# Two PSUM tiles for the sums per item in the second cosine pass, added three groups behind, with two tiles placed in other banks

## The edit

The second tile of sums moves from bank 3 to the upper part of bank 6 and serves both cosine passes; the exponentials leave bank 6 for bank 2. In the second pass the sums are now added three groups behind, as in the first, and TensorE waits for the addition two groups back. Bank 6 also holds the maxima of the edges (`p_max`, columns 0 to 5).

```diff
-        p_exp = ps[:, 6, P:P + 2 * ITEMS].rearrange("p (s j) -> p s j", s=2)
+        p_exp = ps[:, 2, P + 4 * ITEMS:P + 6 * ITEMS].rearrange("p (s j) -> p s j", s=2)
...
-        p_items = {1: [ps[:, 7, 0:ITEMS * ROW], ps[:, 3, 0:ITEMS * ROW]], 2: [ps[:, 7, 0:ITEMS * ROW]]}
+        p_items = [ps[:, 7, 0:ITEMS * ROW], ps[:, 6, 512 - ITEMS * ROW:512]]
...
-                              (3, wide_hots), (-2 if p == 2 else -3, idle)]
+                              (3, wide_hots), (-3, idle)]
...
-                                           in1=p_items[p][at.slot % len(p_items[p])], op0=ALU.mult, op1=ALU.add).then_inc(added, 1)
+                                           in1=p_items[at.two], op0=ALU.mult, op1=ALU.add).then_inc(added, 1)
...
-                    late = -2 if p == 2 else -3
                     steps = [(0, multiply), (0, dot_products), (0, scores), (-1, group_maxima), (-1, new_maxima),
-                             (late, sums_added), (-1, tops), (-1, one_hots), (-1, rises), (-1, less_maxima), (-1, messages)]
+                             (-3, sums_added), (-1, tops), (-1, one_hots), (-1, rises), (-1, less_maxima), (-1, messages)]
...
                 def sums_per_item(at):
-                    to = p_items[p][at.slot % len(p_items[p])]
-                    pe.wait_ge(added, done(e + at.g - len(p_items[p])))
+                    to = p_items[at.two]
+                    pe.wait_ge(added, done(e + at.g - 2))
...
-                    run_pass(pe, [(-2 if p == 2 else -3, idle), (-2, sums_per_item), (-1, maxima_of_edges), (0, spread_scores),
+                    run_pass(pe, [(-3, idle), (-2, sums_per_item), (-1, maxima_of_edges), (0, spread_scores),
                                   (2, rows_of_destinations)], blocks=blocks)
```

## What the kernel has to compute

```python
def _agnn_layer(h, src, dst, beta, n_nodes):
    norm = jnp.sqrt(jnp.sum(h * h, axis=-1, keepdims=True))
    nh = h / jnp.maximum(norm, EPS)
    cos = jnp.sum(nh[src] * nh[dst], axis=-1)
    e = beta * cos
    m = jax.ops.segment_max(e, dst, num_segments=n_nodes)
    ee = jnp.exp(e - m[dst])
    den = jax.ops.segment_sum(ee, dst, num_segments=n_nodes)
    p = ee / den[dst]
    out = jax.ops.segment_sum(h[src] * p[:, None], dst, num_segments=n_nodes)
    return jax.nn.relu(out)
...
for i in range(2):
    h = _agnn_layer(h, src, dst, beta[i], n_nodes)
```

## The kernel as it stood

| | |
|---|---|
| time, median of 3 | 15226.09 us (15214.4 to 15248.49) |
| profiled execution, its own time | 15214.48 us |
| its span | 15212.7 us |
| PE busy | 7911.2 us (52%) |
| PE weight loads | 6259.8 us (41%) |
| DVE busy | 5327.4 us (35%) |
| ACT busy | 2462.2 us (16%) |
| POOL busy | 9415.6 us (62%) |
| granted TensorE clock, mean | 0.503 |

### Profiler output for the unedited kernel

One profiled execution on the slowest core, in us unless ns is written; L12 is line 12 of the kernel. 1 busy time (PEld: TensorE's weight loads), 2 busy tenths in 40 slices (PEclk: granted clock), 3 DMA queues, 4 the chain that ended last, 5 costly groups with the idle time before them and its releaser, 6 DMA issues.

```text
span 15212.7 us, 121564 instructions
## 1 busy us (share of the span) xinstructions
PE 7911.2 (52%) x36524; PEld 6259.8 (41%) x36524; DVE 5327.4 (35%) x12172; ACT 2462.2 (16%) x5914; POOL 9415.6 (62%) x9933
## 2 busy tenths in 40 slices
PE   4311111333333487888878888885454544433333
PEld 1100001233323466666667777774333333333333
DVE  3432124222222355555545555553222222111111
ACT  0000000000000144444434444441000000000000
POOL 4366774566666565666656666665666665666666
PEclk5555555555555555555555555555555555555555
DMA  1000001111111221222222222222222222111112
GB/s 31 3 5 5 5 5 25 37 23 24 23 23 23 28 44 41 45 45 45 42 44 54 54 50 54 53 54 33 44 44 44 44 43 49 24 24 24 24 24 24
DMA packets 430129, 505.88 MB, mean 33 GB/s; under 512 B 235856, under 2 KB 245584, under 8 KB 417584
## 3 DMA queue, kind: packets, MB, share of 16 engines
q0 software_dynamic: 317504, 279.59, 12.6%
q1 hardware_dynamic: 97730, 214.09, 4.1%
q10 hardware_dynamic: 14316, 4.81, 0.2%
HBM read 397.49 MB, written 94.54 MB: 32 GB/s over the span
## 4 chain that ended last, share of the span: by engine, by line
another core or an unknown queue 40%; PE 23%; DVE 17%; issue 16%; POOL 1%; DVEq 1%; ACT 1%; DMA 0%; SPq 0%; ACTq 0%; POOLq 0%
PE ps L1500 6%; PE ps L1465 5%; PE ps L1516 4%; DVE pay_d L1303 2%; DVE pd L1047 2%; PE ps L1490 1%; POOL Z L642 1%; DVE ps L1114 1%; DVE Z L1092 1%; PE ps L1475 1%; PE ps L1534 1%; DVE Z L1153 1%; PE ps L1472 1%; DVE Z L1089 1%
## 5 line engine op out<-in xcount | busy, mean ns | idle before, releaser
L642 POOL DMA_INDIRECT Z<-table,pd x4986 | 4703.8, 943 | 3152.2 <-issue 1585.4
L1516 PE MATMUL ps<-Z 128*128 128x65 f32 x9972 | 2397.9, 412 | 2700.6 <-issue 1377.7
L1516 PEld LDWEIGHTS ps<-Z 128*128 128x128 f32 x9972 | 2240.2, 326 | 2965.9 <-issue 1602.9
L1092 DVE TENSOR_TENSOR Z<-ps,pd 128x768 f32<-128x768 f32 x831 | 794.5, 956 | 5034.0 <-remote 4401.9
L621 POOL DMA_INDIRECT bins_dst<-slot_d x1612 | 1572.3, 975 | 936.2 <-issue 494.0
L642 POOL DMA_INDIRECT Z<-table_a,pd x1662 | 1568.1, 943 | 867.5 <-issue 478.9
L642 POOL DMA_INDIRECT Z<-table_b,pd x1662 | 1568.1, 943 | 822.4 <-issue 482.0
L1465 PE MATMUL ps<-pay_d,Z 128*128 x6648 | 1545.7, 420 | 100.3 <-issue 74.6
L1500 PE MATMUL ps<-Z 128*128 128x65 f32 x6648 | 1564.0, 422 | 0.0
L1465 PEld LDWEIGHTS ps<-pay_d,Z 128*128 128x128 f32 x6648 | 1489.2, 332 | 129.1 <-issue 127.7
L1500 PEld LDWEIGHTS ps<-Z 128*128 128x128 f32 x6648 | 1459.6, 329 | 186.5 <-issue 185.1
(11 more groups left out here) (238 smaller groups left out, 7653.8 us busy)
## 6 DMA issues: line engine op xcount, KB each, us to landing
pay_d<-locals_ SPq DMA_DIRECT2D x92, 1152.0 KB
Z<-table,pd POOLq DMA_INDIRECT x4986
table_b<-pay_d SPq DMA_DIRECT2D x192, 256.0 KB
Z<-table_a,pd POOLq DMA_INDIRECT x1662
Z<-table_b,pd POOLq DMA_INDIRECT x1662
bins_dst<-slot_d POOLq DMA_INDIRECT x1612
table_a<-kept SPq DMA_DIRECT2D x94, 256.0 KB
slot_d<-pay_d SPq DMA_DIRECT2D x62, 91.0 KB
```

Of the source, the lines that this page charges most:

```text
L642: nc.gpsimd.indirect_dma_start(rows[:, slot, j, 0:width], None, ps_.table, bass.IndirectOffsetOnAxis(ap=pdi[:, g * ITEMS + j, ps_.column:p ...
L1092: v.tensor_tensor(hot_d[:, at.three, :, :], every, nodes, ALU.is_equal).then_inc(hot_f_made, 1)
L1516: last = mm(p_pair[:, at.three, bass.ds(offset_of(at, j), ROW)], hot_d[:, at.three, j, :], given, start=False, stop=j == ITEMS - 1)
```

## Expected

It took TensorE and VectorE waiting for each other once per group as the second cosine pass's bound; 15226 + 94 gave near 15310 us, lowered to 15290 us for some remaining gain; range 15000 to 15400 us.

## On the chip

The edit cost 0.92% of the run time.

| | before | after |
|---|---|---|
| time, median | 15228.72 us (10 runs, 15214.4 to 15260.99) | 15381.89 us (8 runs, 15330.31 to 15400.76) |
| ratio to before | | 1.0092, 95% interval 1.0079 to 1.0106 |
| profiled execution, its own time | 15214.48 us | 15380.72 us |
| its span | 15212.7 us | 15378.9 us |
| PE / DVE / ACT busy | 7911.2 / 5327.4 / 2462.2 us | 7901.9 / 5348.7 / 2460.8 us |

The change is slower by 0.92%. (One more execution after the change took 15425.56 us; it is not among the eight.) The busy times are nearly those of before, 9 us less on TensorE, 21 us more on VectorE and 33 us more on GpSimd; all of the loss lies in the second cosine pass: 9.90 - 9.30 = 0.60 us for each of 276 steps from group to group, 164 us, where the spans differ by 166 us.

What follows compares the result with a forecast made beforehand.

Steps and rivals of the forecast that it cites:

- this gain: Second cosine pass: without TensorE's 1.10 us wait a group would take 8.0 us in place of 9.11, 300 us over 277 groups.
- unexplained waits: First cosine pass, VectorE: 413.8 us ahead of the subtraction of maxima, 273.9 us ahead of group maxima; expected in the second.
- The sum: Second cosine pass: 9.35 + 0.3 = 9.65 us a group, 0.34 x 277 = 94 us more, near 15310 us; forecast 15290.
- The way to the other side: Second cosine pass keeps 0.8 us per group, 220 us, giving 15005 us; waits belong to first pass's banks or row stores.

## Looking back

### Why the forecast missed the size, and what made the kernel slower

The main cause: with the sums of the second cosine pass added three groups behind, and beside GpSimd's six gathers per group, TensorE's semaphore signals come microseconds late. VectorE and ScalarE wait for them, and a group takes 9.90 us in place of 9.30; over 276 steps that is 164 us of the 153 to 166 us measured. With one gather of six left in that pass, all of TensorE's recorded signals are on time and the same change makes the kernel faster, 14780 against 15140 us, while the first cosine pass of that run, with its six gathers, keeps its late signals (117 of 182 for the sums). What differs on TensorE is that it no longer pauses in each group; that the missing pause is what makes the signals late is not shown, and a pause alone did not keep them on time in the first pass.

- That the pause of TensorE (1.10 us a group, while VectorE adds the sums) would go: right. After the change TensorE runs from the sums into the maxima, and VectorE's wait for the sums is gone. With few gathers this brought 9.18 - 7.86 = 1.32 us a group, a little more than the 1.10 us of the pause.
- That this gain would be lost, since the first pass already worked this way with unexplained waits, and those waits would come into the second: right, though slower had a chance of only 0.48 against 0.38 for faster. In the second pass VectorE's unexplained waits went from next to none to 414.8 us (subtraction of the maxima) and 239.1 us (group maxima) in 2100 us.
- That the waits hang on TensorE's signals: right, by the semaphore times. That they are absent where TensorE pauses once per group: so in the second pass of the kernel before (9 of 138 recorded signals of the sums late), but wrong as a rule. With one tile and two groups behind in the first pass TensorE paused in each group, and 104 of 145 recorded signals of its sums were late; that pass went from 9.43 to 10.46 us a group.
- The sum: this is the step that failed. The second pass was put at the first pass's 9.35 us plus 0.3 us, "most of" the 0.43 us for its own products of the parts, which made 94 us more in all; then this was marked down to 64 us because some of the gain from the wait should remain. None of it remained: the pass went from 9.30 to 9.90 us a group, 0.60 us more and not 0.34, and the kernel took 153 us more. Neither discount had a row behind it. The products were priced low too: from their first start to the next step's start the timeline has 0.78 us (9021.90 to 9022.68) and not 0.64. With nothing taken off, the sum is 9.35 + 0.43 = 9.78 us, 0.12 us short of the 9.90. That it comes so near is in part luck: from first to last addition the first pass took 9.27 us a group and not 9.35, and no run shows that products add their whole time to a pass that waits for late signals.
- A term that the sum had not: ScalarE works in order, so a late signal of the products holds up its rounded scores, for which TensorE then waits (289.2 us in 70 waits of the second pass after). With ScalarE's copies freed of the products the pass took 9.78 us in place of 9.88 and the kernel 15364 us in place of 15394, so this is worth about 0.1 us a group.
- That the new banks would move nothing: right; with the banks moved alone the kernel took 1.0006 of the kernel before (0.9995 to 1.0017). The second tile with the sums still two groups behind moved nothing either, 0.9993 (0.9984 to 1.0003), which leaves the third group behind as the part that costs. Both ran on a chip on which the changed kernel itself was not run.
- The way to the other side supposed that the late waits belong to the first pass's banks or row stores. The banks are excluded; the row stores cannot be the cause of waits that the second pass now has without them. It stores products instead, and did so before the change with its signals on time.

What stays open: by what path the gathers delay TensorE's signals. The runs cut the number of gathers from six to one and so cannot tell GpSimd's own work on them from their transfers; the other transfers are not it, as they grew (42.60 to 53.09 MB in 1500 us) while the signals came on time. Nor is it shown whether TensorE's work is late or only its signal; in 70 groups the signals of destination rows and sums, whose records end 3.83 us apart, came a median of 0.19 us apart, which speaks for the signal. It is also open why a pause keeps the signals on time in the second pass and not in the first. The second pass has the products of the parts between two series of fp32 matmuls, the first has not; no run varied that. With a wait of TensorE for its own sums put ahead of the maxima in the changed kernel, it took 1.0092 of the kernel before on that chip; without the wait the changed kernel took 1.0092 and 1.0124 in the two other series. Its second pass took 10.07 us a group with the wait and 9.90 and 9.88 without, so the wait brought nothing that shows.

### What to carry to other kernels

Before taking a wait off an engine, look in the same trace for a stage that already runs without that wait: the first pass had 9.3 us a group without the pause, and its level, with the extra work added and nothing taken off, comes within 0.1 to 0.2 us of what the second pass then took, and no gain should have been kept without a row for it. Where TensorE's records end long before its consumers start and the wait is put down to nothing known, compare the times of the semaphore updates with the ends of the records; a stage in that condition isn't bounded by the busy times, and a change that shortens its chain can make it slower, as here. In this kernel fewer gathers beside the matmuls brought the signals back on time; that is worth trying first where the same signs show.

### What the runs showed of the hardware that was not expected

- In the second pass after the change TensorE's semaphore updates came up to 9 us behind the ends of its records (rows of destinations: over 1 us late in 70 of 210, up to 9.16 us), while VectorE's and ScalarE's never came more than 0.02 us late. With one gather of six in the same pass TensorE's were on time too.
- The Trainium skill, "SBUF — State Buffer", section "Who interferes with whom", says of the SBUF ports that DMA never contends with a compute engine and that PE never waits on anyone. No run here looks at the ports. But the time at which TensorE's work is reported did depend on DMAs: cutting GpSimd's indirect DMAs from six to one in the second pass took 614 us off the changed kernel (15394 to 14780 us), with the same matmuls.
- The kernel before took 15402 us on one chip and 15216 to 15229 us in the two other series, 1.1 to 1.2% apart. On the slower one, with the banks moved alone, TensorE's signals were late now and then even with one tile added two groups behind (38 of 158 for the sums), and the second pass took 9.66 us a group.
- The granted TensorE clock stayed at 0.50, the 1.2 GHz level, through both cosine passes in the profiles of all of these runs, at whatever pace the groups went (7.86 to 10.46 us).
